# Reordering the prologue of a fused state-space convolution and LoRA feed-forward kernel

**Trace summary.** One profiled execution on the slowest core, in us unless ns is written; L12 is line 12 of the kernel. 1 busy time (PEld: TensorE's weight loads), 2 busy tenths in 40 slices (PEclk: granted clock), 3 DMA queues, 4 the chain that ended last, 5 costly groups with the idle time before them and its releaser, 6 DMA issues.

```text
span 1217.0 us, 22686 instructions
## 1 busy us (share of the span) xinstructions
PE 1188.2 (98%) x6568; PEld 1145.6 (94%) x6568; DVE 791.1 (65%) x2401; ACT 646.5 (53%) x1556; POOL 439.9 (36%) x517
## 2 busy tenths in 40 slices
PE   5799999999999999999999999999999999999998
PEld 4689999999999999999999999999999999999998
DVE  7866666666576666666666666666666666666563
ACT  5654655555464554655555464654655455464450
POOL 1252523524244342523425243342523425243221
PEclk8899999999999999999999999999999999999999
DMA  7444554644545544553644544553553644544521
GB/s 255 143 119 133 148 130 131 168 111 142 157 108 142 155 127 123 151 134 121 170 117 136 155 116 134 155 135 117 154 139 114 170 126 129 151 128 128 151 74 52
DMA packets 75077, 165.83 MB, mean 136 GB/s; under 512 B 7600, under 2 KB 41136, under 8 KB 75056
## 3 DMA queue, kind: packets, MB, share of 16 engines
q1 hardware_dynamic: 65840, 132.01, 33.3%
q0 software_dynamic: 9216, 33.56, 14.5%
HBM read 89.82 MB, written 42.17 MB: 108 GB/s over the span
## 4 chain that ended last, share of the span: by engine, by line
PE 95%; DVE 2%; ACT 1%; DMA 1%; issue 0%; SPq 0%; DVEq 0%
PE ps_base L1002 66%; PE ps_base L1014 7%; PE ps_y L988 7%; PE ps_u L978 6%; PE ps_y L995 6%; PE ps_base L1037 1%; DMA w_words<-in_w_all_dram 1%; PE ps_h L1009 1%; PE ps_h L970 1%; DVE w_lo L742 0%; DVE u_lo L747 0%; DVE state L768 0%; ACT ps_y L532 0%; ACT ps_y L531 0%; DVE small L671 0%
## 5 line engine op out<-in xcount | busy, mean ns | idle before, releaser
L1002 PE MATMUL ps_base<-w_hi,y_hi 128*128 128x384 f32 x1512 | 521.9, 345 | 0.0
L1002 PE MATMUL ps_base<-w_lo,y_hi 128*128 128x384 f32 x1512 | 512.1, 339 | 0.0
L1002 PE MATMUL ps_base<-w_hi,y_lo 128*128 128x384 f32 x1512 | 511.5, 338 | 0.0
L292 POOL TENSOR_TENSOR s_lo<-state,s_hi 128x512 fp32r<-128x512 f32 x127 | 163.6, 1288 | 378.2 <-ACT s_hi L537 378.2
L1002 PEld LDWEIGHTS ps_base<-w_hi,y_hi 128*128 128x128 f32 x1512 | 284.1, 188 | 4.6
L1002 PEld LDWEIGHTS ps_base<-w_lo,y_hi 128*128 128x128 f32 x1512 | 284.3, 188 | 0.0
L1002 PEld LDWEIGHTS ps_base<-w_hi,y_lo 128*128 128x128 f32 x1512 | 284.3, 188 | 0.0
L768 DVE TENSOR_TENSOR state<-state,ps_y 128x128 f32<-128x128 f32 x384 | 110.3, 287 | 148.2 <-ACT ps_y L532 146.3
L298 POOL TENSOR_TENSOR y_lo<-ym,y_hi 128x512 fp32r<-128x512 f32 x63 | 83.9, 1331 | 321.7 <-ACT y_hi L553 321.7
L531 ACT ACTIVATE ps_y<-state,tab 64x128 f32<-64x128 f32 x384 | 139.6, 364 | 104.3 <-DVE state L768 100.6
L553 ACT ACTIVATE y_hi<-ym 128x512 fp32r<-128x512 f32 x128 | 78.8, 633 | 147.3 <-DVE ym L773 147.3
(11 more groups left out here) (150 smaller groups left out, 1616.1 us busy)
## 6 DMA issues: line engine op xcount, KB each, us to landing
xt_slot<-in_xt_dram SPq DMA_DIRECT2D x64, 512.0 KB, 3.8
slots<-in_x_dram SPq DMA_DIRECT2D x64, 512.0 KB, 3.3
slots<-bias_rows POOLq DMA_DIRECT2D x64, 512.0 KB, 4.6
out_dram<-slots SPq DMA_DIRECT2D x63, 512.0 KB, 2.9
tab_dram<-comb SPq DMA_DIRECT2D x64, 129.5 KB, 2.4
toep<-k_dram SPq DMA_DIRECT2D x64, 128.0 KB, 3.3
tab<-tab_dram SPq DMA_DIRECT2D x63, 129.5 KB, 3.2
w_words<-in_w_all_dram SPq DMA_DIRECT2D x8, 580.0 KB, 9.5
```

Of the source, the lines that this page charges most:

```text
L292: engine.tensor_tensor(s_lo[:, a:b, :], state[:, a:b, :], s_hi[:, a:b, :].bitcast(F32), ALU.subtract).then_inc(s_lo_ready, 1)
L1002: mm = pe.matmul(ps_base[s][:, 0:SEG[s + 1] - SEG[s]], y[:, j % 2, c, :], w[:, c, SEG[s]:SEG[s + 1]], start=(c == 0 and n == 0), stop=(c = ...
```

**Old kernel.**

| what | before |
|---|---|
| median of 3 runs | 1219.11 us (1217.5 to 1219.23) |
| the profiled execution | 1218.73 us, span 1217.0 us |
| TensorE (PE) busy | 1188.2 us, 98% of the span |
| VectorE (DVE) busy | 791.1 us, 65% |
| ScalarE (ACT) busy | 646.5 us, 53% |
| GpSimd (POOL) busy | 439.9 us, 36% |
| granted TensorE clock, 32.4 to 36.5 us | 0.64 |
| granted TensorE clock, 39.8 to 46.8 us | 0.59 |
| granted TensorE clock, 46.8 to 55.3 us | 1.00 |
| granted TensorE clock, 58.4 to 64.5 us | 0.72 |
| granted TensorE clock, 66.4 to 71.0 us | 0.66 |
| granted TensorE clock, 80 to 100 us | 1.00 |
| first linear product of head 0 / of head 1 starts | 39.83 us / 70.79 us |

**Computes.**

```python
# conditioning: H = 64 channels, N = 64 complex states, B = 128 rows, L = 1024
P = (A * dt)[:, :, None] * arange(L)
Cs = Cc * (exp(A * dt) - 1.0) / A
kernel = 2.0 * einsum('hn,hnl->hl', Cs, exp(P)).real
y = irfft(rfft(u * mask, n=2*L) * rfft(kernel, n=2*L))[..., :L] + u * mask * D[:, None]
y = y * mask
# feed-forward over T = B * H tokens, 1024 -> 1024, 8 experts of rank 16, top 2
base = xf @ W_base.T + b_base
w = softmax of the two largest of (xf @ W_router.T), 0 elsewhere
lora = einsum('ter,te,eor->to', einsum('td,erd->ter', xf, A), w, B) * 2.0
out = x + base + lora
```

**Patch.** Head 0's prologue is put in another order on all engines:

- ScalarE makes the first group's four coefficient products (`first_mults`, 8 instructions of 128 x 129, twice 4), which VectorE made before; VectorE keeps the subtractions. ScalarE's weight splits are moved: chunks 0 and 1 after the early table copies, 2 and 3 around the masking, 4 to 7 between the first cross terms of head 1.
- Low parts of weight chunks 0 to 2 are made by GpSimd, those of 3 to 7 by VectorE; VectorE made all eight before, 0 to 2 of them ahead of head 0's masking. The low part of head 0's second state half goes from GpSimd to VectorE.
- The second group's angles, sines and cosines are made in the prologue and not in head 0, with both of their table loads of ScalarE.
- The length masks are one instruction of 128 x 1024 instead of eight of 128 x 128.
- On TensorE, the turns (transposes) and head 1's input product stand ahead of head 0's linear products, with more `keep_warm` transposes (8, 8, 8 and 8).
- The tables go from `comb` to `tab` in SBUF by two DMAs per head, and no longer through DRAM, in all groups.
- In the last head, the last six linear products stand ahead of the LoRA products.

The diff, cut to its core:

```diff
-    DVE_UNITS = 5
+    FIRST_ANGLES_AT = ((), (), (), (), (), (0, 1), (2, 3))
+    FIRST_ANGLES = 4
+
+
+    POOL_UNITS = 3
...
+            def load_tab(j):
+                odd, pair = j % 2, j // 2
+                for half in range(2):
+                    sp.dma_start(tab[N * half:N * (half + 1), j, 0:TROW - 1],
+                                 comb[N * odd:N * (odd + 1), half, pair, 0:TROW - 1]).then_inc(tab_loaded[j], 16)
...
             decay_argument(0)
+            for u in range(POOL_UNITS - 1):
+                weight_low(pool, u, w_lo_first)
             low_f(pool, 0, 0)
-            low_states(pool, 0, 1)
+            decay_argument(1)
+            weight_low(pool, POOL_UNITS - 1, w_lo_first)
             low_f(pool, 1, 1)
...
+            def first_mults(of_re, of_im):
+
+                for dst, half, q in ((term_a, 0, of_re), (term_b, 1, of_im)):
+                    for pair in range(GP):
+                        act.activation(dst[:, pair, :], comb[:, half, pair, 0:NPOS], ACT.Copy,
+                                       scale=cur[:, q, pair:pair + 1]).then_inc(mults_ready, 1)
+
             act.wait_ge(const_ready, 1)
             preload(ACT.Exp)
             split_u(0, 0, 16)
-            weight_high(0)
-            weight_high(1)
             group_decay(0)
             preload(ACT.Sin)
             group_sincos(0)
+
+            re_rows, im_rows = comb[0:N, 0, 0, :], comb[0:N, 1, 0, :]
+            act.wait_ge(powers_ready, 2)
+            act.activation(tab[0:N, 0, 0:NPOS], re_rows[:, 0:NPOS], ACT.Copy).then_inc(early_tab, 1)
+            act.activation(tab[N:P, 0, 0:P], im_rows[:, 0:P], ACT.Copy).then_inc(early_tab, 1)
+            split_g(0)
             act.wait_ge(half_angle, 1)
             act.activation(small[4][:, 0:HP], small[2][:, 0:HP], ACT.Sin, scale=0.5).then_inc(half_sin, 1)
             act.activation(small[5][:, 0:HP], small[3][:, 0:HP], ACT.Sin, scale=-0.5,
                            bias=half_pi[:]).then_inc(half_sin, 1)
-
-            re_rows, im_rows = comb[0:N, 0, 0, :], comb[0:N, 1, 0, :]
-            act.wait_ge(powers_ready, 2)
-            act.activation(tab[0:N, 0, 0:NPOS], re_rows[:, 0:NPOS], ACT.Copy).then_inc(early_tab, 1)
-            act.activation(tab[N:P, 0, 0:P], im_rows[:, 0:P], ACT.Copy).then_inc(early_tab, 1)
             act.activation(tab[N:P, 0, LAM_RE:LAM_RE + 1], re_rows[:, P:NPOS], ACT.Copy).then_inc(early_tab, 1)
             act.activation(tab[0:N, 0, LAM_IM:LAM_IM + 1], im_rows[:, P:NPOS], ACT.Copy).then_inc(early_tab, 1)
             act.activation(tab[N:P, 0, LAM_IM:LAM_IM + 1], im_rows[:, P:NPOS], ACT.Copy,
                            scale=-1.0).then_inc(early_tab, 1)
-            split_g(0)
-            weight_high(2)
+            for u in range(POOL_UNITS - 1):
+                weight_high(u)
             act.wait_ge(early_tab, 5)
             first_state(0)
             cross_terms(0, 0, 1)
-            weight_high(3)
+            act.wait_ge(cur_whole, 1)
+            first_mults(2, 3)
             cross_terms(0, 0, 2)
             split_state(0, 0)
-            for c in range(3, NV):
-                cross_terms(0, 0, c)
-                if c == 4:
-                    act.wait_ge(tab_chain, TAB_STEPS - 1)
-                    for half in range(2):
-                        act.activation(tab[half * N:(half + 1) * N, 0, FCOL:FCOL + NPOS],
-                                       comb[0:N, half, 0, FCOL:FCOL + NPOS], ACT.Copy).then_inc(tab_loaded[0], 8)
-                    act.wait_ge(tab_loaded[0], 16)
-                    split_f(0)
+            act.wait_ge(tab_chain, 2)
+            first_mults(3, 4)
+            cross_terms(0, 0, 3)
+            cross_terms(0, 0, 4)
+            act.wait_ge(tab_chain, 4)
+            for half in range(2):
+                act.activation(tab[half * N:(half + 1) * N, 0, FCOL:FCOL + NPOS],
+                               comb[0:N, half, 0, FCOL:FCOL + NPOS], ACT.Copy).then_inc(tab_loaded[0], 16)
+            act.wait_ge(tab_loaded[0], 32)
+            split_f(0)
+            cross_terms(0, 0, 5)
+            cross_terms(0, 0, 6)
             split_state(0, 1)
+            split_u(1, 1, 16)
+            weight_high(POOL_UNITS - 1)
+            split_y(0, 0, 0)
+            split_y(0, 0, 1)
+            act.wait_ge(tab_loaded[1], 32)
+            split_g(1)
+            split_f(1)
+            weight_high(POOL_UNITS)
+            first_state(1)
+            group_sincos(1)
             preload(ACT.Exp)
+            for c in range(1, 3):
+                cross_terms(1, 1, c)
+                weight_high(POOL_UNITS + 2 * c - 1)
+                weight_high(POOL_UNITS + 2 * c)
+            split_state(1, 0)
+            act.wait_ge(b2_in, 16)
+            act.activation(b2_hi[:], b2_words[:], ACT.Copy, scale=SCALING).then_inc(b2_hi_ready, 1)
             act.wait_ge(const_ready, 7)
             act.activation(parity_r[:], parity[:], ACT.Copy).then_inc(parity_ready, 1)
-            split_u(1, 1, 16)
-            for u in range(HALF, HALF + 2):
-                weight_high(u)
-            split_y(0, 0, 0)
-            split_y(0, 0, 1)
-            act.wait_ge(tab_loaded[1], 16)
-            split_g(1)
-            split_f(1)
-            for u in range(HALF + 2, NC):
-                weight_high(u)
-            act.wait_ge(b2_in, 16)
-            act.activation(b2_hi[:], b2_words[:], ACT.Copy, scale=SCALING).then_inc(b2_hi_ready, 1)
-            early_states(1, 1)
             split_u(2, 2, 32)
...
                     late_states(i + 1, j + 1)
-                if j == 0 and t is not None:
+                first = isinstance(i, int) and i == 0
+                if j == 0 and t is not None and not first:
                     preload(ACT.Sin)
...
+            split_u(0, 0)
+            dve.wait_ge(lens_in, 16)
+            dve.tensor_copy(len_rowf[:], len_row[:]).then_inc(lens_ready, 1)
+            powers(dve, 0)
             for n in range(EXP_STEPS):
...
                     magnitude(quot, angle).then_inc(half_angle, 1)
-                    dve.wait_ge(half_angle, 1)
-                    split_u(0, 0)
-                    powers(dve, 0)
...
+                    split_g(0)
...
+            dve.wait_ge(early_tab, 5)
+            state_step(0, 0, 1)
             tt(s[4], s[3], a_im, ALU.mult, 1)
             tt(s[5], s[7], mag, ALU.mult, 1)
             tt(s[1], s[1], s[2], ALU.subtract, 1)
@@ -886,54 +906,60 @@
             stt(coef[:, 4, :], s[1], -2.0, inv, ALU.mult, ALU.mult, 1)
             settle(0)
             dve.wait_ge(d_in, 16)
-            dve.tensor_copy(cur[:, 2:6, :], coef[:, 2:6, 0:GP]).then_inc(dve_chain, 1)
-            count[0] += 1
-            settle(0)
+            dve.tensor_copy(cur[:, 2:6, :], coef[:, 2:6, 0:GP]).then_inc(cur_whole, 1)
+
+            dve.wait_ge(mults_ready, 2 * GP)
+            dve.wait_ge(cur_whole, 1)
+            dve.tensor_tensor(f_re, term_a[:], term_b[:], ALU.subtract).then_inc(tab_chain, 2)
+            dve.wait_ge(tab_chain, 2)
+            dve.tensor_tensor(comb[:, 0, :, FCOL], comb[:, 0, :, FCOL], cur[:, 5, :], ALU.add).then_inc(taps_ready, 1)
+            state_step(0, 0, 2)
+            split_k(0, k_bank0)
+            dve.wait_ge(mults_ready, 4 * GP)
+            dve.tensor_tensor(f_im, term_b[:], term_a[:], ALU.subtract).then_inc(tab_chain, 2)
+            dve.wait_ge(tab_chain, 4)
+            state_step(0, 0, 3)
             dve.wait_ge(const_ready, 7)
-            tables(dve, 0)
-            split_k(0, k_bank0)
-            dve.wait_ge(lens_in, 16)
-            dve.tensor_copy(len_rowf[:], len_row[:]).then_inc(dve_chain, 1)
-            count[0] += 1
-            settle(0)
-            dve.wait_ge(early_tab, 5)
-            for c in range(1, NV):
-                state_step(0, 0, c)
-                if c == 3:
-                    low_states(dve, 0, 0)
-                for k in range(2 * c - 2, min(2 * c, NC)):
-                    dve.tensor_scalar(mask_cols[:, k, :], len_rowf[:], chunk_pos[:, k:k + 1], None,
-                                      ALU.is_gt).then_inc(masks_ready, 1)
-            weight_low(0)
-            weight_low(1)
-            weight_low(2)
+            own_power(dve, 0)
+            state_step(0, 0, 4)
+            low_states(dve, 0, 0)
+            for c in range(5, NV):
+                state_step(0, 0, c, 1)
+            low_states(dve, 0, 1)
+            dve.wait_ge(lens_ready, 1)
+            dve.tensor_tensor(mask_cols[:], len_rowf[:].unsqueeze(1).broadcast_to([P, NC, P]),
+                              chunk_pos[:].unsqueeze(2).broadcast_to([P, NC, P]), ALU.is_gt).then_inc(masks_ready, 1)
+            dve.wait_ge(masks_ready, 1)
+            mask_y(0, 0)
             split_u(1, 1)
-            dve.wait_ge(masks_ready, NC)
-            mask_y(0, 0)
             mask_y(0, 1)
             low_y(dve, 0, 0, 0)
             low_y(dve, 0, 0, 1)
             split_g(1)
-            for u in range(3, NC):
-                weight_low(u)
```

(115 more changed lines are left out.)

9 lines of the change are left out of this document (removed).

**Forecast.** The prediction took TensorE to bound the kernel from the second head on; gains of 3.0 + 0.8 + 0.7 = 4.5 us in the prologue and last head gave 1214.6 us, range 1211.5 to 1217.6 us.

**After the run.** Change in run time: +6.2%.

| | before | changed |
|---|---|---|
| median | 1217.5 us (1216.35 to 1219.23, 5 runs) | 1293.79 us (1291.68 to 1296.73, 5 runs) |
| ratio | | 1.0624, 95% interval 1.0604 to 1.0645: 6.2% slower |
| span of the profiled execution | 1217.0 us | 1292.0 us |
| TensorE busy | 1188.2 us, 98% | 1212.5 us, 94% |

The changed kernel is some 76 us slower. The page of the changed kernel says where to look: TensorE is idle, and "issue", time in which an engine waits for nothing the profile shows, has 9% of the chain that ended last. The queues that carry instructions stand in part 3.

A forecast was written before the change was run, and what follows sets the result against it.

The forecast's parts named there:

- those 1146 us: The time from the second head on, bounded by TensorE; claimed to be left nearly alone by the change.
- head 0's low part should come 3 to 4 us earlier: Prologue, TensorE's first wait: VectorE loses three weight splits (4.99 us); wide mask costs about 1.1, ScalarE's queue some 0.7.
- the strongest way to the other side: Prologue: GpSimd's splits slow VectorE, ScalarE's queue delays both state chains; about 1221.5 us; slower by over 0.2%: chance 0.07.
- the sum: Gains: 3.0 us to head 1's convolution, 0.8 after it from angle steps and table loads leaving, 0.7 in last head; 4.5.
- for the LoRA weights: Prologue: the third of TensorE's three waits after head 0's convolution, as the forecast listed them.
- The wait of 0.69 us: Last head: a wait of TensorE that the change was to fill, counted as a gain of 0.7 us.

**Why the prediction was wrong.**

The forecast was 1214.6 us, 1211.5 to 1217.6; measured were 1293.79 us.

**The main cause, and the step that failed: "the change leaves those 1146 us nearly alone".** The forecast looked for effects of the change only where the diff has lines, in the prologue and the last head. But 72.5 us of the loss lie in the loop over the groups, whose VectorE code is the same before and after. The change makes VectorE's prologue 13 instructions shorter, so the loop's body of 291 instructions starts just ahead of a border between blocks of 128 and touches four blocks instead of three. VectorE then fetches five blocks of 8,192 bytes in each iteration where it fetched none before, and stands still for 2.7 to 3.0 us at the loop's branch and 3.2 to 4.2 us a few instructions on, in thirteen iterations. A head's states come late, TensorE waits 49.8 us in sum, and its clock, at the lower of its levels for 44.4 us in sum behind the waits, costs 22.2 of another 22.7 us. Three runs show it from both sides: six idle instructions more ahead of the loop took the changed kernel from 1293.79 to 1220.42 us; two more left it at 1293.16 (one run); and the kernel before, with only 11 instructions fewer ahead of its loop, went from 1216.48 to 1288.36 us (one run).

Nothing in the profile of before warns of this by name. What could have been seen: the queue that carries VectorE's instructions moved nothing in the loop (11 packets in all, none between 195 and 1130 us), so the loop ran wholly on instructions that the engine already held; and the diff changes the number of VectorE instructions ahead of a loop. The Trainium skill, "Runtime: NRT & Kernel Launch", § Instruction fetch mechanics, says that a taken branch whose target lies outside the two pages held forces a fetch before execution goes on. The traces agree with the stall behind the branch, 2.94 us in the first such iteration. The page gives blocks of 16 KiB and 256 instructions. With those and a border at the same place, the body would touch three blocks in the kernels with the loss and two in the others, so the stalls alone fit both sizes. The packets do not: VectorE's have 8,192 bytes, come one at a time, and the last two of an iteration start about 132 instructions apart. The measurement decides.

**The prologue: "head 0's low part should come 3 to 4 us earlier".** It came 2.8 us later: both of head 0's low parts were done at 43.1 us, not 40.3. (The first linear product started at 47.57 us, not 39.83, as TensorE first does head 1's input product.) The forecast had named the cause, GpSimd's weight splits slowing VectorE, but only as the strongest way to the other side, with an "about 1221.5 us" that is close to the 1220.42 us of the changed kernel with six idle instructions ahead of its loop. It belonged in the sum. The row for it was there: a split of 1024 columns that took 2.30 us beside GpSimd and 1.22 alone. The trace of that padded kernel has an instruction of VectorE on 32 columns, otherwise 0.2 us, that took 2.63 us beside one of GpSimd's splits, 2.65 us; four more took 2.92 us instead of 0.52 beside the second split, and a split of 1024 columns took 3.32 us instead of 1.22 beside the third. So the price isn't a factor on VectorE's work but the rest of GpSimd's instruction, three times. With the three splits back on VectorE (and the six idle instructions kept) the kernel took 1214.53 us instead of 1220.42, so the move to GpSimd cost 5.9 us.

The Trainium skill, "SBUF — State Buffer", § SBUF: two separate sides, calls the port pair of VectorE and GpSimd an exclusive lock that is held for the whole instruction. The 2.63, 2.92 and 3.32 us here agree with it in kind. The page names VectorE instructions with two SBUF inputs or in a two-port mode as those that need the pair. The delayed ones of 2.92 and 3.32 us read two tensors; the one of 2.63 us is a TENSOR_SCALAR with one, an operation that the page (§ Who interferes with whom) counts among those that can run in a two-port mode. That it ran in one is not shown here.

**The rest of the sum held in kind, once both were out of the way; its size is less sure.** In the changed kernel with the six idle instructions and with the three weight splits back on VectorE, VectorE had both low parts of head 0 at 36.2 us instead of 40.3, 4.1 us earlier, where 3 to 4 were forecast. From head 1's first state to its third cross term ScalarE took 11.9 us, where some 12 were forecast, and it stood idle for only 0.5 us between the first state and the split of the first half of the states: its queue was very nearly the limit, as forecast, though the weight splits put back on VectorE ran just as long beside it. Head 1's convolution came at 55.78 instead of 58.42 us, 2.6 us where 3.0 were forecast. From there to head 0's LoRA products it took 7.3 us instead of 8.0, 0.8 less, as forecast. (The forecast says that TensorE waits there "for the LoRA weights"; the row has it wait for hwt_lo, the low part of the routed activations.) A gain that the forecast did not have came behind them, 1.4 us up to head 1's turn: the granted clock was 1.00 there instead of 0.91.

These sizes are of two single traces, of 1211.9 and 1217.0 us, 5.1 us apart. By the timed runs that kernel is only 0.18% faster than before (0.09% to 0.28%), 1.9 us, less than half of the 4.5 us of the sum: the profiled execution of before, at 1218.73 us, was 2.4 us over its median of 1216.38, and the other one, at 1213.57 us, 1.0 us under its own. Which terms are smaller in the median executions is open. And that 1214.53 us lies so close to the forecast 1214.6 is luck: the forecast took a larger gain off a higher start, 1219.11 us.

**The last head: 0.7 us forecast, 0.4 measured.** The wait of 0.69 us was filled: in the changed kernel with six idle instructions VectorE's last addition ended 3.33 us after the head's turn instead of 4.30. But from that turn to the end of the span it took 6.57 us instead of 6.95, since the end came 3.24 us after the last addition instead of 2.65.

**What to carry to other kernels.**

Count the instructions ahead of a hardware loop and in it, on each engine, whenever a diff changes them: a loop that starts a few instructions earlier can fetch its code in every iteration (one that grows by a few might too; no run here tried it), and the profile says so only by the packets of the instruction queues and by gaps released by "issue" at the loop's branch. If such gaps appear, a few idle instructions ahead of the loop are the test and, here, the cure for 73 us; how many depends on where the loop lies (six did it, two did not). And work moved to GpSimd can be paid by VectorE's critical instructions: here one of 0.2 us waited for nearly the whole of GpSimd's 2.65 us.

**What the runs showed of the hardware.**

- The instruction packets on VectorE's queue have 8,192 bytes. Those on queue 8 have 16,384; eleven of them are 180 KB, about TensorE's program of 2,780 instructions of 64 bytes. A loop body of 291 instructions that touches three blocks of 128 (counted from the border that the stalls show) ran with no fetch in 195 to 1130 us; one that touches four had 59 fetches there, five per iteration. Why five is not shown. Four blocks in the body and one fetched ahead, in a store for four blocks, would give it; the times of the packets fit that, and no run tells it from others.
- The two gaps of an iteration were 2.7 to 3.0 and 2.9 to 4.2 us long in the three kernels with the loss.
- Thirteen waits of TensorE of some 3.8 us each (49.8 in sum) cost another 22.7 us by the slower matmuls behind them: granted clock 0.50 from 213 to 217 us, 1.00 from 174 to 184, and the lower level for 44.4 us in sum behind twelve of the waits.
- A VectorE instruction on 128 x 32 took 2.63 us beside GpSimd's split of 128 x 1160 (2.65 us), and 0.18 us without it.
